# A selective scan with a mixture of experts on one core: six input terms on GpSimd, five over tokens, and a last chunk summed in two ways

## The diff under test

Of the 16 input terms of a chunk six are made on GpSimd, five over tokens and five on VectorE (before: seven, four, five). In the last chunk it is three, four and nine (before: four, three, nine), and VectorE makes the product with C for state 15 alone (before: 13 and 15). The last chunk's skip term and its states 0 to 11 are summed turned, then read and turned back into `y_ps`; states 12 to 15 are added on top with the identity. The tables of slots are new throughout, and the diagonal matrix is gone. The core of the diff (left out: the tables of slots and banks, the lines on `d_diag` and its semaphore):

```diff
-POOL_B = [1, 3, 6, 8, 11, 13, 15]
-TOKEN_B = [4, 7, 10, 14]
-POOL_B_LAST = [1, 5, 9, 13]
-TOKEN_B_LAST = [3, 7, 11]
-
-DVE_C_LAST = [13, 15]
+POOL_B = [1, 3, 6, 8, 13, 15]
+TOKEN_B = [4, 7, 10, 12, 14]
+POOL_B_LAST = [1, 5, 9]
+TOKEN_B_LAST = [3, 7, 11, 13]
+
+DVE_C_LAST = [15]
...
+TURNED_LAST = 12
...
-BANK_LAST = {"O0": 2, "P0": 2}
+BANK_LAST = {"O0": 2, "P0": 1}
...
 def turned(c):
 
-    return c < CHUNKS - 1
+    return STATES if c < CHUNKS - 1 else TURNED_LAST
...
-            def make_d_diag():
-                act.wait_ge(s_weights, 16 * N_WEIGHTS)
-                for k in range(KD):
-                    nc.scalar.activation(d_diag[:, k], ident[:], ACT.Copy, scale=d_par[:, k:k + 1]).then_inc(s_diag, 1)
...
-                act.wait_ge(s_sum, STATES * (c + 1))
+                act.wait_ge(s_sum, STATES * c + turned(c))
                 nc.scalar.copy(yz[:], y_ps[:]).then_inc(s_yread, 1)
...
-                    if (c := due("skip", turn, slot)) is not None and turned(c):
+                    if (c := due("skip", turn, slot)) is not None:
                         skip_term(c)
-                    if (c := due("read_y", turn, slot)) is not None and turned(c):
+                    if (c := due("read_y", turn, slot)) is not None:
                         read_y(c)
                     if (c := due("rows", turn, slot)) is not None:
                         out_rows(c)
...
             def finish_y(c):
                 dve.wait_ge(s_xz, 2 * KD * (c + 1))
-                if turned(c):
+                if c < CHUNKS - 1:
                     dve.wait_ge(s_yback, c + 1)
                     V.tensor_tensor(yz[:], y_ps[:], z[:, c % 2], ALU.mult).then_inc(s_yz, 1)
...
             def add_skip(c):
                 if c > 0:
                     pe.wait_ge(s_yz, c)
-                if turned(c):
-                    pe.wait_ge(s_skip, KD * (c + 1))
-                    turn_tokens(du, True, False)
-                else:
-                    pe.wait_ge(s_diag, KD)
-                    for k in range(KD):
-                        mm(y_ps[:, k], d_diag[:, k], u[:, k], start=True, stop=False)
+                pe.wait_ge(s_skip, KD * (c + 1))
+                turn_tokens(du, True, False)
 
             def sum_states(c, s):
                 g = state(c, s)
                 if g == CHUNKS * STATES - 1:
                     for k in range(KD):
                         pe.wait_ge(s_last_hc, k + 1)
-                        mm(y_ps[:, k], ident[:], hc[:, g % Y_RING, k], start=False, stop=True).then_inc(s_last_sum, 1)
+                        mm(y_ps[:, k], ident[:], hc[:, g % Y_RING, k], start=False, stop=True, skip_group_check=True
+                           ).then_inc(s_last_sum, 1)
                     return
                 if s in dve_c(c):
                     pe.wait_ge(s_hc_dve, dve_c(c).index(s) + 1)
                 else:
                     pe.wait_ge(s_hc, C_POOL_N[c, s] + 1)
-                if turned(c):
-                    ins = turn_tokens(hc[:, g % Y_RING], False, s == STATES - 1)
+                if s < turned(c):
+                    ins = turn_tokens(hc[:, g % Y_RING], False, s == turned(c) - 1)
                 else:
                     for k in range(KD):
-                        ins = mm(y_ps[:, k], ident[:], hc[:, g % Y_RING, k], start=False, stop=(s == STATES - 1))
+                        ins = mm(y_ps[:, k], ident[:], hc[:, g % Y_RING, k], start=False, stop=False,
+                                 skip_group_check=True)
                 ins.then_inc(s_sum, 1)
 
             def turn_back(c):
@@ -1154,7 +1144,9 @@
                 y_t = yz[:].rearrange("p k (h i) -> p (k h) i", h=2)
                 for k in range(KD):
                     for t in range(NT):
-                        ins = nc.tensor.transpose(y_ps[:, k, t * P:(t + 1) * P], y_t[:, t, k * P:(k + 1) * P], ident[:])
+                        ins = mm(y_ps[:, k, t * P:(t + 1) * P], y_t[:, t, k * P:(k + 1) * P], ident[:],
+                                 start=(t == 0), stop=(t == NT - 1 and c < CHUNKS - 1), is_transpose=True,
+                                 skip_group_check=True)
                 ins.then_inc(s_yback, 1)
...
```

More of the change, by code:

```diff
@@ L48 @@
 SLOTS = QUARTERS * STATES
-TENSOR = {"T0": 318, "R0": 382, "Z0": 372, "Z1": 373, "Z2": 379, "Z3": 380, "X0": 403, "D0": 490, "D1": 492, "B0":
[3 rows of a table removed]
-BANK = {"T0": 1, "R0": 2, "Z0": 0, "Z1": 1, "Z2": 2, "Z3": 0, "X0": 0, "D0": 1, "D1": 2, "B0": 1, "U0": 1, "U1": 0,
-        "A0": 2, "A1": 1, "A2": 2, "A3": 1, "A4": 2, "M0": 0, "M1": 1, "G0": 0, "M2": 0, "G1": 1, "G2": 1, "M3": 0,
-        "G3": 2, "M4": 0, "O0": 2, "P0": 1}
-BANK_LAST = {"O0": 2, "P0": 2}
-TENSOR_MORE = {"gates_in": 419, "less1": 427, "less2": 434, "skip_sum": 636, "back": 887}
@@ L59 @@
[L59 to L63, removed]
@@ L64 @@
-SYNC = {"load_x": -132, "save_bc": 165, "residual": 586, "send": 1120}
-WHEN = {**TENSOR, **TENSOR_MORE, **VECTOR, **SCALAR, **POOL, **SYNC}
-WHEN_FIRST = {"T0": -249, "R0": -93, "Z0": -184, "Z1": -137, "Z2": 570, "Z3": 607, "X0": -77, "D0": -16, "D1": 38,
[4 rows of a table removed]
[L72 to L75, removed]
@@ L77 @@
-WHEN_BEFORE_LAST = {"O0": 1010, "O1": 1017, "O2": 1019, "O3": 1029, "O4": 1063, "OS": 1114, "rows": 1266, "P0": 1423,
-                    "out": 1420, "send": 1429, "residual": 1084}
-WHEN_LAST = {"A0": 686, "A1": 706, "A2": 748, "A3": 750, "A4": 752, "M0": 713, "M1": 752, "G0": 750, "M2": 762, "G1":
[3 rows of a table removed]
-             "residual": 1116}
-AT_STATE = {"load_b": -13, "load_c": 63, "spread_b": 273, "bx_pool": 349, "bx": 281, "bx_t": 200, "turn_bx": 315,
-            "decay0": 220, "decay1": 229, "scan0": 311, "scan1": 312, "keep": 295, "times_c": 406, "times_c_dve": 317,
+TENSOR = {"T0": 336, "R0": 381, "Z0": 370, "Z1": 371, "Z2": 376, "Z3": 378, "X0": 417, "D0": 495, "D1": 496, "B0":
[3 rows of a table added]
@@ new lines @@
+BANK = {"T0": 1, "R0": 2, "Z0": 0, "Z1": 1, "Z2": 2, "Z3": 0, "X0": 0, "D0": 1, "D1": 2, "B0": 1, "U0": 1, "U1": 1,
+        "A0": 2, "A1": 1, "A2": 2, "A3": 1, "A4": 0, "M0": 0, "M1": 1, "G0": 0, "M2": 0, "G1": 1, "G2": 1, "M3": 0,
+        "G3": 2, "M4": 0, "O0": 2, "P0": 1}
+BANK_LAST = {"O0": 2, "P0": 1}
+TENSOR_MORE = {"gates_in": 424, "less1": 425, "less2": 431, "skip_sum": 638, "back": 884}
+VECTOR = {"stats": 209, "top": 383, "gate1": 396, "dtu0": 476, "dtu1": 486, "hid0": 718, "hid1": 742, "gated0": 734,
+          "hid2": 743, "gated1": 747, "gated2": 866, "hid3": 794, "gated3": 875, "hid4": 861, "yz": 887}
@@ new lines @@
+SCALAR = {"norm": 231, "xnt": 244, "ratio": 307, "silu_xz": 296, "save": 334, "part1": 335, "part2": 338, "part3":
+          351, "soft": 387, "skip": 446, "read_y": 783, "rows": 1021, "out": 1064, "b_t": 433, "u0": 460, "u1": 476}
+POOL = {"rstd": 246, "diff": 394, "gates": 395}
+SYNC = {"load_x": -118, "save_bc": 257, "residual": 734, "send": 1119}
+WHEN = {**TENSOR, **TENSOR_MORE, **VECTOR, **SCALAR, **POOL, **SYNC}
+WHEN_FIRST = {"T0": -248, "R0": -197, "Z0": -246, "Z1": -215, "Z2": 555, "Z3": 573, "X0": -35, "D0": 114, "D1": 233,
[4 rows of a table added]
+              791, "gated3": 964, "hid4": 860, "norm": -251, "xnt": -180, "ratio": 51, "silu_xz": -152, "save": -139,
+              "part1": 4, "part2": 224, "part3": 276, "soft": -104, "skip": 403, "b_t": 136, "u0": 480, "u1": 488,
+              "rstd": -227, "diff": -22, "gates": 243, "save_bc": 220, "less_part": -222, "selectors": 483, "last_up":
+              2388}
@@ new lines @@
+WHEN_BEFORE_LAST = {"O0": 975, "O1": 991, "O2": 993, "O3": 1010, "O4": 1019, "OS": 1071, "rows": 1420, "P0": 1366,
+                    "out": 1423, "send": 1265, "residual": 762}
+WHEN_LAST = {"read_y": 904, "back": 832, "A0": 675, "A1": 679, "A2": 692, "A3": 694, "A4": 695, "M0": 650, "M1": 699,
[3 rows of a table added]
+             "send": 1194, "residual": 664}
+AT_STATE = {"load_b": 36, "load_c": 107, "spread_b": 284, "bx_pool": 287, "bx": 299, "bx_t": 198, "turn_bx": 313,
+            "decay0": 218, "decay1": 225, "scan0": 316, "scan1": 317, "keep": 289, "times_c": 347, "times_c_dve": 357,
@@ L212, in mixed_layer_program @@
         d_par = sb("d_par", [P, KD])
-        d_diag = sb("d_diag", [P, KD, P])
         a_log = sb("a_log", [P, KD, STATES])
@@ L292, in mixed_layer_program @@
         s_less = sem("less_part_made")
-        s_diag = sem("d_diag_made")
         s_x = [sem("x_even_loaded"), sem("x_odd_loaded")]
@@ L745, in _ @@
                         make_less_part()
-                    if due("diag", turn, slot) is not None:
-                        make_d_diag()
                     if (c := due("part1", turn, slot)) is not None:
@@ L1002, in project_scan @@
                 for k in range(KD):
-                    pe.wait_ge(s_yz, c + 1 if turned(c) else c + 1 + k)
+                    pe.wait_ge(s_yz, c + 1 if c < CHUNKS - 1 else c + 1 + k)
```

(2 more changed lines are left out.)

## The program it belongs to

```
xn = layernorm(x)
xz = xn @ W_in + b_in;  u = silu(first half, 256 wide);  z = second half
B, C = split(u @ W_x + b_x)             # 16 states each
dt = softplus(u @ W_dt + b_dt)
for each token t, for each of 16 states s:
    h[s] = h[s] * exp(dt_t * A[s]) + (dt_t * u_t) * B_t[s]
    y_t += h[s] * C_t[s]
y = (y + D * u) * silu(z)
out = x + y @ W_out + b_out + experts(xn)   # 8 routed experts, top 2, and 2 shared ones
```

## Baseline

| | before |
|---|---|
| time, median of 3 runs | 515.4 us |
| profiled execution, its own time | 514.73 us |
| its span in the profile | 512.8 us |
| TensorE matmul busy | 451.0 us (88%) |
| VectorE busy | 442.1 us (86%) |
| GpSimd busy | 442.3 us (86%) |
| ScalarE busy | 406.6 us (79%) |
| mean granted TensorE clock | 0.975 |

### Profiler output for the unedited kernel

The page is one execution under the profiler, slowest core; times in us unless marked ns, Lnnn a source line. Parts: engine busy times, 40 slices in busy tenths (PEclk is TensorE's granted clock), DMA queues, the critical chain, the costliest instruction groups (busy, mean ns, idle before and its releaser), DMA issues.

```text
span 512.8 us, 7071 instructions
## 1 busy us (share of the span) xinstructions
PE 451.0 (88%) x2186; PEld 272.0 (53%) x2186; DVE 442.1 (86%) x610; ACT 406.6 (79%) x702; POOL 442.3 (86%) x259
## 2 busy tenths in 40 slices
PE   7748895889899898999899899999899898789996
PEld 2325554664565545564466645664565545544443
DVE  1395979998999979998999979998999889998971
ACT  4796978998789977998889978998789976657511
POOL 2683999999998999989999999999998989979410
PEclk9977998999999999999999999999999999889999
DMA  7241325433244323624246324634254342432201
GB/s 185 87 144 42 108 83 148 139 104 109 72 139 139 109 80 106 201 92 113 79 117 186 107 82 103 205 96 116 80 131 141 109 107 99 123 104 82 82 20 42
DMA packets 45731, 56.57 MB, mean 110 GB/s; under 512 B 8574, under 2 KB 22142, under 8 KB 45694
## 3 DMA queue, kind: packets, MB, share of 16 engines
q1 hardware_dynamic: 44048, 56.08, 37.5%
q10 hardware_dynamic: 1550, 0.05, 0.2%
q0 software_dynamic: 96, 0.00, 0.0%
HBM read 53.49 MB, written 2.62 MB: 109 GB/s over the span
## 4 chain that ended last, share of the span: by engine, by line
PE 30%; DVE 30%; ACT 23%; issue 14%; ACTq 1%; DVEq 1%
DVE h_ring L883 25%; ACT decay_ps L649 7%; PE job_ps L1051 5%; PE job_ps L1043 4%; PE job_ps L1041 4%; PE y_ps L1149 4%; ACT bx_t L671 3%; PE y_ps L1108 3%; PE decay_ps L1119 3%; DVE hid L846 2%; ACT xn L545 2%; PE job_ps L995 2%; ACT L739 2%; ACT du L682 1%; PE y_ps L1157 1%
## 5 line engine op out<-in xcount | busy, mean ns | idle before, releaser
L510 POOL TENSOR_TENSOR hc<-h_ring,c_sb 128x1024 f32<-128x1024 f32 x126 | 295.6, 2365 | 18.8 <-DVE h_ring L883 11.8
L649 ACT ACTIVATE decay_ps<-dt,a_neg 128x512 f32<-128x512 f32 x194 | 131.3, 685 | 45.1 <-DVE h_ring L883 44.6
L500 POOL TENSOR_TENSOR bx_pool<-dtu,b_sb 128x1024 f32<-128x1024 f32 x53 | 125.5, 2368 | 0.0
L1108 PE MATMUL y_ps<-ident,hc 128*128 128x128 f32 x896 | 116.3, 276 | 1.9 <-POOL hc L510 1.9
L1108 PEld LDWEIGHTS y_ps<-ident,hc 128*128 128x128 f32 x896 | 104.4, 143 | 24.6 <-issue 14.8
L883 DVE TENSOR_TENSOR_SCAN h_ring<-decay_ps,carry,bx_pool 128x512 f32<-128x512 f32 x78 | 95.6, 1266 | 2.4 <-ACT decay_ps L649 1.9
L883 DVE TENSOR_TENSOR_SCAN h_ring<-decay_ps,carry,bx_dve 128x512 f32<-128x512 f32 x68 | 83.6, 1262 | 0.0
L1119 PE MATMUL decay_ps<-ident,bx_t 128*128 128x128 f32 x248 | 38.8, 286 | 22.3 <-DVE h_ring L883 22.2
L883 DVE TENSOR_TENSOR_SCAN h_ring<-decay_sb,carry,decay_ps 128x512 f32<-128x512 f32 x46 | 56.0, 1259 | 0.6 <-PE decay_ps L1119 0.6
L860 DVE TENSOR_TENSOR bx_dve<-b_ps,dtu 128x1024 f32<-128x1024 f32 x44 | 52.8, 1200 | 3.6 <-PE b_ps L1101 3.6
L671 ACT ACTIVATE bx_t<-dtu_t,b_t 128x256 f32<-128x256 f32 x124 | 52.5, 494 | 0.0
(11 more groups left out here) (116 smaller groups left out, 611.3 us busy)
## 6 DMA issues: line engine op xcount, KB each, us to landing
c_sb<-bc_rows SPq DMA_DIRECT2D x128, 256.0 KB, 3.4
b_sb<-bc_rows SPq DMA_DIRECT2D x53, 256.0 KB, 3.6
x_t<-in_L_attn_x_dram SPq DMA_DIRECT2D x8, 256.0 KB, 4.5
x_res<-in_L_attn_x_dram SPq DMA_DIRECT2D x8, 256.0 KB, 2.8
out_dram<-out_sb SPq DMA_DIRECT2D x8, 256.0 KB, 5.2
w<-in_L_ffn_routed_w_dram SPq DMA_DIRECT2D x3, 256.0 KB, 4.0
bc_rows<-bc_sb SPq DMA_DIRECT2D x8, 64.0 KB, 1.6
w_in<-in_L_attn_W_in_dram SPq DMA_DIRECT2D x1, 256.0 KB, 3.3
```

Of the source, the lines that this page charges most:

```text
L500: pool.tensor_tensor(bx_pool[:, i % BX_POOL_RING], dtu[:, c % 2], b_sb[:, i % B_RING].unsqueeze(1).to_broadcast([P, KD, CHUNK]), ALU.mult) ...
L510: pool.tensor_tensor(hc[:, g % Y_RING], h_ring[:, :, g % H_RING], c_sb[:, g % C_RING].unsqueeze(1).to_broadcast([P, KD, CHUNK]), ALU.mult) ...
L649: nc.scalar.activation(decay_s[:, k], dt[:, c % 2, k], ACT.Exp, scale=a_neg[:, k, s:s + 1]).then_inc(s_decay, 1)
L1108: ins = mm(y_ps[:, t // 2, at:at + P], src[:, k, t * P:(t + 1) * P], ident[:], start=first and t % 2 == 0 and k == 0, stop=last and t % 2 ...
```

## Expected

GpSimd was taken to bound the steady chunks, with VectorE next, and TensorE the last chunk. From 515.4 us, 8.5 for the steady chunks and 5 for the last chunk came off: 502 us, range 496 to 510.

## On the chip

Run time went up by 0.72%.

| | before | after |
|---|---|---|
| time, median of 6 runs each | 515.52 us (514.95 to 516.84) | 519.98 us (518.69 to 520.54) |
| ratio after / before, 95% interval | | 1.0072 [1.0049, 1.0095] |
| profiled execution, its own time | 514.73 us | 520.52 us |
| its span | 512.8 us | 518.7 us |
| GpSimd busy | 442.3 us | 427.0 us |

The kernel became 4.5 us slower, where 13.4 us less was forecast. GpSimd lost 15.3 us of work, as the change says, and the time rose. Executions of one kernel differ by some us with the granted clock of TensorE (the new kernel took 518.7 us at 0.980 to 0.983 and 520.5 us at 0.974 to 0.978), so 1 us between two runs says little.

What follows compares the result with a forecast made beforehand.

Steps and rivals of the forecast that it cites:

- in the steady chunks GpSimd sets the pace: Steady chunks: GpSimd, busy 53.03 of 55 us, limits; one product with B less shortens a chunk by roughly 1.3 us.
- four scalings on ScalarE "which overlap": First seven chunks: ScalarE gains four scalings of 0.49 us each per chunk, said to overlap with other work.
- the gain of 8.5 us forecast for the steady chunks: Steady chunks: VectorE stops the gain after roughly 1.3 us a chunk; over some six and a half chunks, 8.5 us.
- The last chunk: 5 us forecast: Last chunk: TensorE ends last and gets 11 us less work, of which 5 us was counted as saved time.
- The prices of a state: Last chunk, TensorE: a state costs 1.72 us with the identity, 0.87 turned; twelve states save 10.2 us.
- the limit: Last chunk: the last scan, on VectorE, becomes the limit and the projections behind the last sum stay.
- The skip term: Last chunk, TensorE: the skip term costs 3.53 us, turned about 0.87, saving 2.7 us.
- The strongest way to the other side: Scans wait for turns queued on TensorE, 1 us a chunk lost, start some microseconds dearer: 518 us; slower given 0.08.

## Review

### Why the prediction was wrong

The main cause of the 4.5 us: the change took work from an engine that nothing on the steady loop waited for, GpSimd, and put work on ScalarE, ahead of the decays that VectorE waits for. Once a chunk ScalarE runs a burst of silu and softplus and writes no decay meanwhile; the four added scalings (1.7 us) came right behind that burst. A steady period at full clock rose from 57.94 to 59.04 us, and VectorE's idle time in it from 3.3 to 4.5 us.

**The failed step: "in the steady chunks GpSimd sets the pace".** I read that from the busy shares (53.03 of 55 us against 51.68 for VectorE). With one of its products with B cut to two columns, nothing added elsewhere, the old kernel took 515.78 us instead of 515.52 (ratio 0.998, interval 0.994 to 1.002). The trace of before had the answer: VectorE's waits in the steady stretch (150 to 420 us; waiter, what it waited for, us in total, times, longest) are

```profile
DVE dtu L840 <- ACT job_ps L622: 11.4, 10, 2.1
DVE h_ring L883 <- ACT decay_ps L649: 2.7, 11, 0.5
DVE hid L846 <- ACT hid L629: 2.5, 5, 1.5
```

and none is for GpSimd. VectorE, whose records cover 54.6 us of a 58 us period, idles because ScalarE spends 11 us of each chunk on silu, softplus and three table loads and writes no decay meanwhile. GpSimd, busier still (56 of the 58 us), works off a backlog and even waited 1.4 us a chunk for VectorE.

The Trainium skill's page "Perfetto Trace Analysis", section "Identifying the Most-Contended Engine", takes the engine with the highest occupancy as the one to optimize first. Here that engine, relieved of 2.1 us in 58, gave nothing; the measurement decides.

**The second failed step: four scalings on ScalarE "which overlap".** The prediction put them at nothing without a reason; the gain of 8.5 us forecast for the steady chunks was a loss of 6.2 in the traces (about 1 us of it from a dip of the clock in one period), with 3.65 more at the start. ScalarE is the least busy engine, and it is on the loop all the same: by the trace it idles 2 of the 29 us from the silu of the input projection to the first decay behind the softplus. The second steady period of each run shows where the time goes (about 1.24 us from the gated output to the silu come on top):

| kernel | silu to first decay behind the burst, us | from there to the next gated output, us |
|---|---|---|
| before | 29.2 | 27.5 |
| before, one GpSimd product cut to two columns | 29.2 | 27.5 |
| before, with the new lists | 30.8 | 28.0 |
| the same, scalings behind the two decays | 29.2 | 28.1 |
| after | 31.2 | 26.6 |
| after, scalings and one dt*u moved | 29.5 | 28.2 |
| after, order around the burst as before | 29.8 | 27.7 |

The lists alone, with the old slots, made the kernel 15.6 us slower (531.09 us); with the four scalings moved behind the two decays that VectorE waits for, it took 520.34 us, and the first stretch is as short as before. That place, between ScalarE's burst and the first decay, is the main cost of the fifth token state in the old slots; the 0.6 us a chunk that stay lie behind the burst, where VectorE waits 0.50 us for a decay behind the moved scalings. The new tables of slots hide part of it by giving VectorE side work there, and pay in VectorE's order. With the scalings behind those decays, and VectorE's product dt*u behind a scan instead of between its halves, the new kernel's first stretch fell by 1.6 us, but VectorE then waited 1.44 us for TensorE's spread of the experts' gates and the period stayed (59.00 us). With that spread ahead of the experts' products as well, the new kernel took 517.11 us (ratio to the kernel before 1.002 instead of 1.007), and the period 58.69 us, where the kernel before has 57.94. Of these last 0.75 us, 0.6 are in the first stretch, where ScalarE's own work is as long as before (27.1 us); it waits more for TensorE there. ScalarE in that kernel:

```profile
174.30 0.69 ACT L599 ACTIVATE part<-job_ps,bias_x 120x512 bf16<-120x512 f32 x1 [0.45 <-PE job_ps L1083]
189.73 0.69 ACT L615 ACTIVATE dt<-job_ps,bias_dt 128x512 f32<-128x512 f32 x1 [0.60 <-PE job_ps L1044]
```

and in the kernel before, where the first of these waits is missing:

```profile
186.34 0.69 ACT L620 ACTIVATE dt<-job_ps,bias_dt 128x512 f32<-128x512 f32 x1 [0.29 <-PE job_ps L1051]
```

So the trace puts most of the rest on TensorE's new slots and not on ScalarE's added work; no run moved them back, so this is not shown by experiment.

Of the start, 1.5 us are seen in the traces (the first token state's turn stands behind three input projections on TensorE instead of two: its scan begins at 45.86 instead of 44.37 us), and about 1.3 us went away with the scalings and dt*u moved (first gated output at 102.06 instead of 103.32 us). The clock has a part in both: it was 0.83 between 20 and 50 us with the moves and 0.72 without, and a run whose chunks 0 to 6 were those of the kernel before had its first gated output at 101.24 instead of 99.67 us, with 0.66 instead of 0.77 there. How the 3.65 us divide is open.

**The last chunk: 5 us forecast, 4.0 in the traces.** The prices of a state were right (0.87 against 1.72 us on TensorE), and so was the limit: VectorE's scans became the chain, and the projections behind the last sum stayed. The skip term was mis-sized: its 3.53 us were taken at the lower clock, and at the full clock the same matmuls took 1.98 us, so turning it saves about 0.9 us and not 2.7; without that dip the end is some 3.3 us shorter. But with the old steady chunks and the old slots for the scans the new last chunk gave nothing (516.02 against 516.44 us before). So part of that gain may only make up for the busier state in which the new steady chunks hand over; this is open.

**The strongest way to the other side came close, by another engine.** It was put at 518 us, a fifth token state that makes scans wait, 1 us lost a chunk, and a dearer start; the kernel took 519.98 us, lost 1.1 us a chunk and had a dearer start. I gave slower 0.08. Its reason was not the one found: the waits were for ScalarE's decays and softplus, not for turns queued on TensorE, and ScalarE was busy 89% of the 55 us, not above 90% as all four engines were said to be.

### What to carry to other kernels

A busy share of 96% does not make an engine the limit: look in the waits for someone who waits for it, and take a little of its work away to see. Where an engine does a long burst that the others do not need, the first instruction behind the burst that they do need is a dear place, here 10 us for four instructions in seven chunks; work moved to that engine belongs behind it, even if the engine is the least busy one. Tables of slots found for one assignment are part of it: the same lists cost 15.6 us in one order and about 5 in another. And before a row is used as a price, its granted clock should be read beside it: the skip term's 3.53 us were 1.98 at full clock.

### What the runs showed of the hardware

A switch of ScalarE's tables cost 1.30 us from its start to the start of the next instruction (192.33 to 193.63 in the kernel after), with the next instruction right behind it. The Trainium skill's page "ScalarE: Activation LUTs", section "What ACT_TABLE_LOAD costs", gives about 1.28 us for the load, which agrees, and a further 1.38 us of draining for each switch, which this switch does not show: 0.02 us lie ahead of its load and 0.02 behind it.
